# Attention in one core: weighing the values by groups of 8, 8, 8 and 1 key tiles instead of six groups of 4 and one of 1

## Chip, cores and metric

The kernel runs on one core of a Trainium2 chip. The metric is the device time of one execution in microseconds (us). All times below are of the kernel before.

## What is computed

A network of several stages runs over 16 images of 56 x 56 tokens with 32 channels. The change touches one of them, plain softmax attention over the 3136 tokens of an image:

```python
def _L2_attn_ref(input, Wq, Wk, Wv):
    q = jnp.einsum('bsd,ed->bse', input, Wq)
    k = jnp.einsum('bsd,ed->bse', input, Wk)
    v = jnp.einsum('bsd,ed->bse', input, Wv)
    scores = jnp.einsum('bqe,bke->bqk', q, k) / D
    attn = jax.nn.softmax(scores, axis=2)
    return jnp.einsum('bqk,bke->bqe', attn, v)
```

Here there are 16 images, 3136 tokens each, and 32 channels. The other stages (window attention, a triangle product, two mixtures of experts, a state-space layer) keep their code.

## The kernel before, in words

`phase_attn` holds the stage. The keys of an image are cut into 25 tiles of 128 (`KT`), the queries into 7 chunks of 448 (`NCH`, `CH`). For each chunk the scores are made transposed, 128 keys on the partitions and 448 queries along the row, so that the probabilities can be the moving operand of the weighing matmul without a transpose.

Four pieces of work go round:

- **Maxima** (`largest`, L852): for the *next* image, TensorE makes each of the 25 x 7 blocks of scores in the other orientation, f16, into a ring of three PSUM banks (banks 4 to 6, `RING`), and VectorE reduces each to its largest value (L950). After 175 of them the 25 x 128 maxima are negated, turned (`turn`, L858) and stored as two more rows of the queries, by DMA. With 7 sums to add up of the image before (`add_up`, L864) these are the 183 *items* of an image. Item j may only be issued when the read of item j-3 has ended (`ring_free`).
- **Scores** (`score`, L883): f16, two key tiles to a *step* (a pair), so 13 steps to a chunk, the last of one tile. A step fills two of the four PSUM banks 0 to 3. Step s may start when ScalarE has read step s-2, as these two share their banks.
- **Exponentials** (L936): ScalarE turns each step (128 x 896, the last 128 x 448) into f32 probabilities in SBUF.
- **Weighing** (`weigh`, L897): the 128 x 32 values of a key tile are the weights and the 448 columns of probabilities move. Each key tile uses 32 columns of the array, so four tiles (a *unit*) stand side by side, and all units of a chunk add up in bank 7. f32 makes two passes, so a unit of four tiles is 8 matmul instructions in the trace. A chunk has 7 units: six of four tiles and one of one tile. After a chunk, ScalarE copies bank 7 to SBUF (`move`, L928); the next chunk's first weighing waits for that.

TensorE's order is written out in `body`: the scores of unit v+1 stand between the slots of unit v, one item and one score in turn (four slots to a unit), and then unit v is weighed:

```python
for v in range(NCH * UNITS):
    ahead = [(s, k) for s in steps(v + 1) for k in tiles(s)] if v + 1 < NCH * UNITS else []
    for j in range(SIDE):
        if SIDE * v + j >= LATE:
            item(b, u, SIDE * v + j - LATE, more)
        for s, k in ahead[j:j + 1]:
            score(b, u, s, k)
    weigh(b, u, v)
```

The first 12 slots of an image (`LATE`) hold no item, since the next image's keys are still being loaded. The last image has no maxima to make for a next one, so its scores stand alone. Every engine works through its own list in order.

Of the kernel before, what the change touches and what calls it, by code (L numbers as in the profile page):

```python
# [9 lines left out]
ACT = mybir.ActivationFunctionType  # L10
# [3 lines left out]
P = 128  # L14
# [4 lines left out]
CH = 448  # L19
NCH = T // CH  # L20
# [707 lines left out]
def phase_attn(nc, PS, const, keys_d, queries_d, values_d, sigma_d, out_d):  # L728
# [8 lines left out]
    PAIRS = -(-KT // 2)  # L737
    STEPS = NCH * PAIRS
    SIDE = P // C
    UNITS = -(-KT // SIDE)  # L740
# [2 lines left out]
    ITEMS = MAXES + 1 + NCH  # L743
    SUMS_BANK = 7
    LATE = 12
    assert ITEMS % RING == 0 and ITEMS + LATE <= NCH * UNITS * SIDE
    with Phase(nc, "attn") as ph:
        cst = ph.sb("const", [P, const.shape[1]])
# [3 lines left out]
        keys = [ph.sb(f"keys{u}", [ROWS_K, TPAD], F16) for u in range(2)]  # L752
        queries = [ph.sb(f"queries{u}", [ROWS_K, TPAD], F16) for u in range(2)]
        values = [ph.sb(f"values{u}", [P, KT, C]) for u in range(2)]
        probs = ph.sb("probs", [P, 2, 4, 2, CH])
        block_max = ph.sb("block_max", [P, KT, NCH])
        neg = ph.sb("neg", [P, KT])
        token = ph.sb("token", [P, 1])
# [23 lines left out]
        def steps(v):  # L782

            c, m = v // UNITS, v % UNITS
            return [c * PAIRS + p for p in range(2 * m, min(2 * m + 2, PAIRS))]

        def tiles(s):
            p = s % PAIRS
            return range(2 * p, min(2 * p + 2, KT))

        def ring_bank(j):
            return PS[:, RING_BANK + j % RING, :]

        def images(eng, body):

            for b in range(B):
                body(b, b % 2, b < B - 1)

        def first_image(b):
            return isinstance(b, int) and b == 0  # L800
# [40 lines left out]
        @block.tensor  # L841
        def _(pe):
            def ring_free(b, j):
                pe.wait_ge(ring_used, b * ITEMS + j + 1)

            def largest(b, u, n):

                if n == 0:

                    pe.wait_ge(loaded, 2 * LOADED if first_image(b) else b * LOADED + LOADED)  # L850
                ring_free(b, n)
                pe.matmul(ring_bank(n)[:, 0:CH], queries[u][0:PARTS, n // NCH * P:(n // NCH + 1) * P],  # L852
                          keys[u][0:PARTS, n % NCH * CH:(n % NCH + 1) * CH], start=True, stop=True).then_inc(max_ready, 1)

            def turn(b):
                ring_free(b, MAXES)
                pe.wait_ge(neg_ready, b + 1)
                pe.transpose(ring_bank(MAXES)[0:KT, 0:P], neg[:, :], cst[:, at["ident"]]).then_inc(neg_turned, 1)  # L858

            def add_up(b, u, c, j, base):  # L860

                ring_free(base, j)
                pe.wait_ge(sums_moved, b * NCH + c + 1)
                pe.matmul(ring_bank(j)[0:C + 1, 0:CH], combine[:, :], sums[u][:, c * CH:(c + 1) * CH], start=True, stop=True).then_inc(combined, 1)  # L864

            def item(b, u, j, more):

                if more and j < MAXES:
                    largest(b + 1, 1 - u, j)
                elif more and j == MAXES:  # L870
                    turn(b + 1)
                elif more and j < ITEMS and not first_image(b):
                    add_up(b - 1, 1 - u, j - MAXES - 1, j, b + 1)
                elif not more and j < NCH:
                    add_up(b - 1, 1 - u, j, j, b + 1)

            def score(b, u, s, k):
                if k == tiles(s)[0]:
                    if s == 0:
                        pe.wait_ge(rows_stored, b * 32 + 32)  # L880
                    if s >= 2:
                        pe.wait_ge(probs_ready, b * STEPS + s - 1)
                mm = pe.matmul(PS[:, 2 * ((s + u) % 2) + k % 2, 0:CH], keys[u][:, k * P:(k + 1) * P],  # L883
                               queries[u][:, s // PAIRS * CH:(s // PAIRS + 1) * CH], start=True, stop=True)
                if k == tiles(s)[-1]:
                    mm.then_inc(scores_ready, 1)

            def weigh(b, u, v):
                c, m = v // UNITS, v % UNITS
                if m == 0 and not (first_image(b) and c == 0):  # L890
                    pe.wait_ge(sums_moved, b * NCH + c)
                if v == 0:
                    pe.wait_ge(values_loaded[u], (b - u) * 8 + 16)
                pe.wait_ge(probs_ready, b * STEPS + steps(v)[-1] + 1)
                for k in range(SIDE * m, min(SIDE * m + SIDE, KT)):
                    side = slice(C * (k % SIDE), C * (k % SIDE) + C)
                    mm = pe.matmul(PS[side, SUMS_BANK, 0:CH], values[u][:, k, :], probs[:, (c + u) % 2, k // 2 % 4, k % 2, :],  # L897
                                   start=(k < SIDE), stop=(k >= KT - SIDE))
                if m == UNITS - 1:
                    mm.then_inc(sums_ready, 1)  # L900

            def body(b, u, more):
                for s in steps(0):
                    for k in tiles(s):
                        score(b, u, s, k)
                for v in range(NCH * UNITS):
                    ahead = [(s, k) for s in steps(v + 1) for k in tiles(s)] if v + 1 < NCH * UNITS else []
                    for j in range(SIDE):
                        if SIDE * v + j >= LATE:
                            item(b, u, SIDE * v + j - LATE, more)  # L910
                        for s, k in ahead[j:j + 1]:
                            score(b, u, s, k)
                    weigh(b, u, v)

            pe.wait_ge(fixed_loaded, 32)
            pe.wait_ge(cleared, 9)
            for n in range(MAXES):
                largest(0, 0, n)
            turn(0)
            images(pe, body)  # L920
            for c in range(NCH):
                add_up(B - 1, 1, c, NCH + c, B)

        @block.scalar
        def _(act):
            def move(b, u, c):
                act.wait_ge(sums_ready, b * NCH + c + 1)
                act.activation(sums[u][:, c * CH:(c + 1) * CH], PS[:, SUMS_BANK, 0:CH], ACT.Copy).then_inc(sums_moved, 1)  # L928

            def body(b, u, more):  # L930
                for s in range(STEPS):
                    n, c, p = len(tiles(s)), s // PAIRS, s % PAIRS

                    act.wait_ge(scores_ready, b * STEPS + s + 1)
                    bank = 2 * ((s + u) % 2)
                    act.activation(probs[:, (c + u) % 2, p % 4, 0:n, :], PS[:, bank:bank + n, 0:CH], ACT.Exp,  # L936
                                   scale=sigma[:, 0:1]).then_inc(probs_ready, 1)
                    if c > 0 and p == 1:
                        move(b, u, c - 1)
                move(b, u, NCH - 1)  # L940

            act.preload_act_table_set(LN_EXP)
            act.wait_ge(fixed_loaded, 32)
            images(act, body)
# [1678 lines left out]
def hybrid_block(nc, x, ident_d, win_c, ln1_c, tri_c, ln2_c, wf_c, ln_c, attn_c, pick1_c, ffn2_c, mamba_c, wide_c, pick2_c, ffn3_c, out):  # L2623
# [4 lines left out]
    with nc.sbuf_tensor("X", tall, F32) as X, nc.psum_tensor("PS", [P, 8, 512], F32) as PS:  # L2628
# [23 lines left out]
        with nc.sbuf_tensor("N2", tall, F32) as N:  # L2652
            phase_ln(nc, "ln3", X, N, PS, ln_c)
            phase_attn_prep(nc, N, PS, attn_c, keys_d, queries_d, values_d, sigma_d)
        phase_attn(nc, PS, attn_c, keys_d, queries_d, values_d, sigma_d, sums_d)
        phase_attn_add(nc, X, PS, sums_d, inv_d, pick1_c)

# [59 lines left out]
```

## Time and profile before

| what | value |
|---|---|
| time, median of 3 runs | 5964.98 us (5963.15 to 5969.47) |
| the profiled execution's own time | 5962.43 us |
| its span, first to last instruction | 5960.3 us |
| attention: first to last score matmul | 1553.5 to 3547.9 us |
| busy over the whole span | PE 5075.2, DVE 4407.7, ACT 2928.9, POOL 313.1 us |
| maxima reads (L950, DVE) | 2800, 1549.3 us busy |
| exponentials (L936, ACT) | 1456, 1347.3 us busy |
| weighing (L897, PE) | 5600, 750.4 us busy |

How to read it: PE is TensorE, PEld its weight loads, DVE VectorE, ACT ScalarE. Matmuls are pipelined, so the time of one in a row (0.35 us) is longer than the distance from its start to the next start; distances between starts are what counts below. The time in brackets behind a row is how long the engine had been idle before it, and what ended that.

### The profile page before, as it was taken

How to read it: one execution, taken by the hardware profiler on the slowest of the kernel's cores; microseconds unless marked ns; L12 is line 12 of the kernel's file. 1: busy time of each engine (PE TensorE's matmuls, PEld its weight loads, DVE VectorE, ACT ScalarE, POOL GpSimd, SP SyncE). 2: the span in 40 equal slices, each digit the busy share in tenths (PEclk: the TensorE clock that was granted, in tenths of full speed). 3: DMA queues.
4: the chain of work that ended last, by engine and by line, in shares of the span. 5: the costliest groups of instructions: out<-in, count | busy, mean ns of one | idle time of the engine just before them, and what ended most of it. 6: DMA issues, size and time to landing. Idle time of an engine off the chain costs nothing. (4 is left out here: it accounts for less than half of the span.)

```text
span 5960.3 us, 106877 instructions
## 1 busy us (share of the span) xinstructions
PE 5075.2 (85%) x43065; PEld 2316.2 (39%) x43065; DVE 4407.7 (74%) x7274; ACT 2928.9 (49%) x4592; POOL 313.1 (5%) x146
## 2 busy tenths in 40 slices
PE   4767766864999999999999976997999999997698
PEld 2444435631232333332333313443444444443344
DVE  7897775455887888887888814766888888886577
ACT  1323334540476666666666663024666666664300
POOL 0232210000000000000000001001000000001000
PEclk7887888986799999999999997998999999998799
DMA  1000000026000000000000001002111111113101
GB/s 51 2 2 2 2 2 24 22 66 178 1 12 23 20 15 15 14 15 28 15 15 15 15 23 45 0 23 71 28 40 37 37 29 40 34 28 78 39 0 44
DMA packets 59036, 171.08 MB, mean 29 GB/s; under 512 B 33024, under 2 KB 37120, under 8 KB 51968
## 3 DMA queue, kind: packets, MB, share of 16 engines
q1 hardware_dynamic: 57680, 158.13, 10.4%
q10 hardware_dynamic: 912, 6.69, 0.5%
q8 instruction: 321, 5.26, 0.4%
q14 instruction: 123, 1.01, 0.1%
HBM read 97.00 MB, written 67.57 MB: 28 GB/s over the span
## 5 line engine op out<-in xcount | busy, mean ns | idle before, releaser
L950 DVE TENSOR_REDUCE attn_block_max<-PS 128x1 f32<-128x448 f32 x2800 | 1549.3, 618 | 323.5 <-PE PS L852 319.2
L936 ACT ACTIVATE attn_probs<-PS,attn_sigma 128x896 f32<-128x896 f32 (+1 forms) x1456 | 1347.3, 975 | 633.8 <-PE PS L883 633.7
L852 PE MATMUL PS<-attn_keys,attn_queries 96*128 96x448 f16 x2800 | 1011.0, 368 | 74.7 <-DMA attn_queries<-queries_d 61.2
L883 PE MATMUL PS<-attn_queries,attn_keys 98*128 98x448 f16 x2800 | 952.6, 355 | 27.9 <-ACT attn_probs L936 24.1
L897 PE MATMUL PS<-attn_probs,attn_values 128*32 128x448 f32 x5600 | 750.4, 552 | 2.3 <-ACT attn_probs L936 2.3
L852 PEld LDWEIGHTS PS<-attn_keys,attn_queries 96*128 96x128 f16 x2800 | 272.9, 97 | 907.6 <-DVE attn_block_max L950 710.8
L2326 DVE TENSOR_TENSOR mamba_mix<-mamba_ex,mamba_gs 128x896 f32<-128x896 f32 x448 | 486.5, 1086 | 18.8 <-DVE mamba_xs L2305 11.0
L2109 ACT ACTIVATE mamba_ex<-PS 128x448 f32<-128x448 f32 x896 | 438.0, 540 | 113.4 <-PE PS L1960 112.4
L396 PE MATMUL PS<-ffn_xe,ffn_const 128*128 128x448 f32 x896 | 419.7, 552 | 20.9 <-DVE ffn_xe L533 19.8
L883 PEld LDWEIGHTS PS<-attn_queries,attn_keys 98*128 98x128 f16 x2800 | 260.0, 98 | 260.8 <-ACT attn_probs L936 128.5
L533 DVE TENSOR_TENSOR ffn_xe<-N,PS 128x448 f32<-128x448 f32 x448 | 266.7, 619 | 101.4 <-PE PS L387 79.2
L1972 PE MATMUL PS<-mamba_mix,mamba_xe 128*32 128x112 f32 x7168 | 270.0, 264 | 49.9 <-DVE mamba_mix L2326 45.1
L1449 PE MATMUL PS<-win_const,win_probs 128*128 128x128 f32 x1024 | 172.5, 316 | 124.9 <-DVE win_attn_t L1601 116.9
L1960 PE MATMUL PS<-mamba_mov,mamba_stat 128*128 128x448 bf16 x896 | 248.1, 359 | 0.0
L1972 PEld LDWEIGHTS PS<-mamba_mix,mamba_xe 128*32 128x32 f32 x7168 | 172.1, 109 | 171.7 <-issue 103.2
L897 PEld LDWEIGHTS PS<-attn_probs,attn_values 128*32 128x32 f32 x5600 | 121.3, 108 | 288.0 <-issue 262.0
L396 PEld LDWEIGHTS PS<-ffn_xe,ffn_const 128*128 128x128 f32 x896 | 161.0, 191 | 158.5 <-DVE ffn_xe L533 100.8
L1568 POOL TENSOR_TENSOR win_probs<-win_probs,win_inv 113x1568 f32<-113x1568 f32 x64 | 182.8, 2856 | 630.7 <-DVE win_inv L1646 630.7
L434 ACT ACTIVATE ffn_gate_t<-PS 96x448 bf16<-96x448 bf16 x56 | 30.2, 539 | 355.0 <-PE PS L377 355.0
L1449 PEld LDWEIGHTS PS<-win_const,win_probs 128*128 128x128 f32 x1024 | 129.0, 160 | 161.7 <-DVE win_attn_t L1601 147.5
L1551 ACT ACTIVATE win_ot<-PS 128x196 f32<-128x196 f32 x64 | 21.3, 333 | 333.9 <-PE PS L1462 333.9
L1601 DVE TENSOR_TENSOR win_attn_t<-PS,win_rel_mask 128x512 f32<-128x512 f32 x256 | 164.5, 674 | 28.0 <-PE PS L1449 27.6
(293 smaller groups left out, 7230.0 us busy)
## 6 DMA issues: line engine op xcount, KB each, us to landing
mamba_taps<-tokens_d SPq DMA_DIRECT2D x64, 392.0 KB, 6.9
out_d<-mamba_out SPq DMA_DIRECT2D x32, 392.0 KB
mamba_add_val<-out_d SPq DMA_DIRECT2D x16, 784.0 KB, 34.8
attn_keys<-keys_d SPq DMA_DIRECT2D x16, 588.0 KB, 5.2
attn_queries<-queries_d SPq DMA_DIRECT2D x16, 588.0 KB, 7.0
sums_d<-attn_result SPq DMA_DIRECT2D x16, 404.2 KB
values_d<-prep_vt SPq DMA_DIRECT2D x16, 400.0 KB, 4.3
attn_values<-values_d SPq DMA_DIRECT2D x16, 400.0 KB, 7.4
```

What stands on the lines that cost most here:

```text
L396: pe.matmul(acc, cst[:, at["expert"]][:, e * P:(e + 1) * P], xe[:, n % XES, :], start=(e == 0), stop=False).then_inc(mixed, 1)
L533: dve.tensor_tensor(xe[:, n % XES, :], N[:, bass.ds(g, 1), cols].rearrange("p o t -> p (o t)"), PS[:, 2 + n % SPREADS, 0:CH], ALU.mult).th ...
L852: pe.matmul(ring_bank(n)[:, 0:CH], queries[u][0:PARTS, n // NCH * P:(n // NCH + 1) * P], keys[u][0:PARTS, n % NCH * CH:(n % NCH + 1) * CH] ...
L883: mm = pe.matmul(PS[:, 2 * ((s + u) % 2) + k % 2, 0:CH], keys[u][:, k * P:(k + 1) * P], queries[u][:, s // PAIRS * CH:(s // PAIRS + 1) * C ...
L897: mm = pe.matmul(PS[side, SUMS_BANK, 0:CH], values[u][:, k, :], probs[:, (c + u) % 2, k // 2 % 4, k % 2, :], start=(k < SIDE), stop=(k >= ...
L936: act.activation(probs[:, (c + u) % 2, p % 4, 0:n, :], PS[:, bank:bank + n, 0:CH], ACT.Exp, scale=sigma[:, 0:1]).then_inc(probs_ready, 1)
L950: dve.tensor_reduce(block_max[:, n // NCH, n % NCH:n % NCH + 1], ring_bank(n)[:, 0:CH], AX.X, ALU.max).then_inc(ring_used, 1)
L1449: mm = pe.transpose(PS[:, 4 + q % 2, n * P:(n + 1) * P], probs[:, s % DEEP, lanes:lanes + 2, :].rearrange("p h m -> p (h m)"), cst[:, at[" ...
L1960: pe.matmul(PS[:, 5 + d, 0:CH], stat[:, s, d, r, :], mov[:, s, d, r, :], start=True, stop=True).then_inc(S["e_ready"], 1)
L1972: mm = pe.matmul(PS[C * g:C * g + C, 7, r * CHUNK:(r + 1) * CHUNK], xe[:, s, lanes:lanes + C], mix[:, r % 2, d, h, :], start=odd == 0, sto ...
L2109: act.activation(ex[:, r % 2, d].rearrange("p h l -> p (h l)"), PS[:, 5 + d, 0:CH], ACT.Exp).then_inc(S["exp_ready"], 1)
L2326: dve.tensor_tensor(mix[:, r % 2], ex[:, r % 2], g, ALU.mult).then_inc(S["mix_done"], 1)
```

## The change

The units of a chunk are taken two by two, as groups of 8, 8, 8 and 1 key tiles. The scores of a whole group ahead (four steps) stand between 8 slots (4 slots where the group ahead is the lone tile), and then the whole group is weighed, 8 tiles in a row. The probabilities lie in a ring of eight steps, counted on through chunks and images; the buffer is as large as before. ScalarE's copy of the sums moves from behind the second exponential of a chunk to behind the fourth. The PSUM banks are not changed: three for the maxima, four for the scores, one for the sums.

```diff
+    PROBS = 8
+    SLOTS = (8, 8, 4, 8)
+    GROUPS = [[c * UNITS + m for m in (a, a + 1) if m < UNITS] for c in range(NCH) for a in range(0, UNITS, 2)]
...
-        probs = ph.sb("probs", [P, 2, 4, 2, CH])
+        probs = ph.sb("probs", [P, PROBS, 2, CH])
...
-                    mm = pe.matmul(PS[side, SUMS_BANK, 0:CH], values[u][:, k, :], probs[:, (c + u) % 2, k // 2 % 4, k % 2, :],
+                    mm = pe.matmul(PS[side, SUMS_BANK, 0:CH], values[u][:, k, :], probs[:, (b * STEPS + c * PAIRS + k // 2) % PROBS, k % 2, :],
...
             def body(b, u, more):
-                for s in steps(0):
-                    for k in tiles(s):
-                        score(b, u, s, k)
-                for v in range(NCH * UNITS):
-                    ahead = [(s, k) for s in steps(v + 1) for k in tiles(s)] if v + 1 < NCH * UNITS else []
-                    for j in range(SIDE):
-                        if SIDE * v + j >= LATE:
-                            item(b, u, SIDE * v + j - LATE, more)
-                        for s, k in ahead[j:j + 1]:
+                def of(group):
+                    return [(s, k) for v in group for s in steps(v) for k in tiles(s)]
+
+                for s, k in of(GROUPS[0]):
+                    score(b, u, s, k)
+                j = -LATE
+                for i, group in enumerate(GROUPS):
+                    ahead = of(GROUPS[i + 1]) if i + 1 < len(GROUPS) else []
+                    slots = SLOTS[i % len(SLOTS)]
+                    for n in range(slots):
+                        if j >= 0:
+                            item(b, u, j, more)
+                        j += 1
+                        for s, k in ahead[n * len(ahead) // slots:(n + 1) * len(ahead) // slots]:
                             score(b, u, s, k)
-                    weigh(b, u, v)
+                    for v in group:
+                        weigh(b, u, v)
...
-                    act.activation(probs[:, (c + u) % 2, p % 4, 0:n, :], PS[:, bank:bank + n, 0:CH], ACT.Exp,
+                    act.activation(probs[:, (b * STEPS + s) % PROBS, 0:n, :], PS[:, bank:bank + n, 0:CH], ACT.Exp,
                                    scale=sigma[:, 0:1]).then_inc(probs_ready, 1)
-                    if c > 0 and p == 1:
+                    if c > 0 and p == 3:
                         move(b, u, c - 1)
```

**TensorE, around the end of a chunk.** L852 (L855 after the change) is a maximum for the next image, L883 (L886) a score, L897 (L900) a weighing; x4 are four tiles. Before, from the weighing of a chunk's fifth unit on:

```order
L897 MATMUL PS<-attn_probs,attn_values 32x448 x4
L852 MATMUL PS<-attn_keys,attn_queries 128x448
L883 MATMUL PS<-attn_queries,attn_keys 128x448
L852 MATMUL PS<-attn_keys,attn_queries 128x448 x3
L897 MATMUL PS<-attn_probs,attn_values 32x448 x4
L852 MATMUL PS<-attn_keys,attn_queries 128x448
L883 MATMUL PS<-attn_queries,attn_keys 128x448
```

With the change, from the weighing of the units three and four (the second group) on:

```order
L900 MATMUL PS<-attn_probs,attn_values 32x448 x8
L855 MATMUL PS<-attn_keys,attn_queries 128x448 x4
L886 MATMUL PS<-attn_queries,attn_keys 128x448
L900 MATMUL PS<-attn_probs,attn_values 32x448 x8
L855 MATMUL PS<-attn_keys,attn_queries 128x448
L886 MATMUL PS<-attn_queries,attn_keys 128x448
```

The lone score now stands behind all four maxima of its run, and the run behind the last group of 8 is eight maxima and eight scores in turn, where there were four and four between two weighings.

**TensorE, at the start of an image.** The same lines; here of the first image, whose first 12 slots hold no maximum, as those of each image. Before:

```order
L883 MATMUL PS<-attn_queries,attn_keys 128x448 x8
L897 MATMUL PS<-attn_probs,attn_values 32x448 x4
L883 MATMUL PS<-attn_queries,attn_keys 128x448 x4
L897 MATMUL PS<-attn_probs,attn_values 32x448 x4
L883 MATMUL PS<-attn_queries,attn_keys 128x448 x4
L897 MATMUL PS<-attn_probs,attn_values 32x448 x4
L852 MATMUL PS<-attn_keys,attn_queries 128x448
```

With the change:

```order
L886 MATMUL PS<-attn_queries,attn_keys 128x448 x16
L900 MATMUL PS<-attn_probs,attn_values 32x448 x8
L886 MATMUL PS<-attn_queries,attn_keys 128x448 x4
L855 MATMUL PS<-attn_keys,attn_queries 128x448
L886 MATMUL PS<-attn_queries,attn_keys 128x448
```

Sixteen scores instead of eight now stand ahead of an image's first weighing.

## Rows read from the trace of the kernel before

**Rows 1.** Busy time and clock by stretch: PE, PEld, DVE, ACT, POOL, clock, DMA:
```profile
2600.00:2800.00 200.00, 195.72 (x1155) 62.08 (x1153) 167.82 (x304) 140.45 (x158) 0.00 (x0) 1.00 0.04 11
```
**Rows 2.** Waits from 1560 to 3440 us: total, times, longest:
```profile
PE PS L883 <- ACT attn_probs L936: 17.8, 42, 0.7
PE PS L852 <- DMA attn_queries<-queries_d: 2.7, 7, 0.6
```
**Rows 3.** Timeline of one unit: start, us, engine, line, count, idle before:
```profile
3000.75 0.36 PE L852 MATMUL PS<-attn_keys,attn_queries 96*128 96x448 f16 x1
...
3001.15 2.22 DVE L950 TENSOR_REDUCE attn_block_max<-PS 128x1 f32<-128x448 f32 x4 [0.31 <-PE PS L852]
3001.33 0.35 PE L883 MATMUL PS<-attn_queries,attn_keys 98*128 98x448 f16 x1
...
3001.72 1.90 ACT L936 ACTIVATE attn_probs<-PS,attn_sigma 128x896 f32<-128x896 f32 x2 [0.62 <-PE PS L883]
3001.82 0.10 PEld L852 LDWEIGHTS PS<-attn_keys,attn_queries 96*128 96x128 f16 x1 [0.20 <-DVE attn_block_max L950]
...
3002.10 0.35 PE L883 MATMUL PS<-attn_queries,attn_keys 98*128 98x448 f16 x1
...
3002.38 0.96 PE L897 MATMUL PS<-attn_probs,attn_values 128*32 128x448 f32 x8
...
3003.27 0.36 PE L852 MATMUL PS<-attn_keys,attn_queries 96*128 96x448 f16 x1
```
**Rows 4.** Timeline of the run with one score and four maxima:
```profile
3008.32 0.36 PE L852 MATMUL PS<-attn_keys,attn_queries 96*128 96x448 f16 x1
...
3008.72 1.05 PE L852 MATMUL PS<-attn_keys,attn_queries 96*128 96x448 f16 x3
3008.72 4.49 DVE L950 TENSOR_REDUCE attn_block_max<-PS 128x1 f32<-128x448 f32 x8 [0.31 <-PE PS L852]
...
3009.40 0.10 PEld L852 LDWEIGHTS PS<-attn_keys,attn_queries 96*128 96x128 f16 x1 [0.59 <-DVE attn_block_max L950]
3009.70 0.16 PEld L897 LDWEIGHTS PS<-attn_probs,attn_values 128*32 128x32 f32 x8 [0.20 <-ACT attn_probs L936]
...
3010.59 0.36 PE L852 MATMUL PS<-attn_keys,attn_queries 96*128 96x448 f16 x1
```
**Rows 5.** Timeline, PE: lone-tile weighing of one chunk, and of the next:
```profile
3012.23 0.94 PE L897 MATMUL PS<-attn_probs,attn_values 128*32 128x448 f32 x2
3013.10 0.36 PE L852 MATMUL PS<-attn_keys,attn_queries 96*128 96x448 f16 x1
...
3029.63 0.94 PE L897 MATMUL PS<-attn_probs,attn_values 128*32 128x448 f32 x2
```
**Rows 6.** Timeline: maxima alone, ahead of the first image:
```profile
1456.04 14.44 DVE L950 TENSOR_REDUCE attn_block_max<-PS 128x1 f32<-128x448 f32 x27 [13.27 <-PE PS L852]
```
**Rows 7.** Timeline, last image, scores alone: exponentials, and a score that waits:
```profile
3449.85 3.70 ACT L936 ACTIVATE attn_probs<-PS,attn_sigma 128x896 f32<-128x896 f32 x4
3450.91 0.11 PEld L883 LDWEIGHTS PS<-attn_queries,attn_keys 98*128 98x128 f16 x2 [1.16 <-ACT attn_probs L936]
```
**Rows 8.** Timeline: an item that waits for VectorE, with a score behind it:
```profile
3440.31 0.27 PE L858 MATMUL PS<-attn_const,attn_neg 128*25 128x128 f32 x1 [1.28 <-DVE attn_neg L953]
...
3440.42 0.35 PE L883 MATMUL PS<-attn_queries,attn_keys 98*128 98x448 f16 x1
...
3440.81 1.01 ACT L936 ACTIVATE attn_probs<-PS,attn_sigma 128x896 f32<-128x896 f32 x1 [1.12 <-PE PS L883]
```
**Rows 9.** Timeline, PE: the stage's end, four tiles and one weighed in a row:
```profile
3548.61 1.69 PE L897 MATMUL PS<-attn_probs,attn_values 128*32 128x448 f32 x10 [0.39 <-ACT attn_probs L936]
3550.23 0.56 PE L864 MATMUL PS<-attn_sums,attn_combine 128*33 128x448 f32 x1
```
**Rows 10.** Timeline, PE, last image: lone-tile weighing of two chunks in a row:
```profile
3469.28 0.94 PE L897 MATMUL PS<-attn_probs,attn_values 128*32 128x448 f32 x2
...
3482.80 0.94 PE L897 MATMUL PS<-attn_probs,attn_values 128*32 128x448 f32 x2
```

## Prediction

> **What bounds the kernel now.** I read three views in this order. First the busy time by stretch, to see which engine fills the attention stage: in a stretch of 200 us TensorE is busy 195.7, VectorE 167.8, ScalarE 140.5, at the full granted clock [rows 1]. TensorE is the bound; VectorE has a sixth left. Then the waits: over 1880 us of the stage TensorE lost 17.8 us to exponentials and 2.7 us to loads [rows 2]. Then the timeline, since only distances between starts show what TensorE's order costs. A unit of eight f16 matmuls and one weighing takes 3003.27 - 3000.75 = 2.52 us [rows 3]. Eight f16 starts lie in 3002.10 - 3000.75 = 1.35, so a step is 0.19 (the first one behind a weighing 0.20). From the last score to the weighing are 0.28, from there to the next f16 start 0.89. A weighing so takes 1.17 out of the f16 stream. With one tile instead of four it takes 0.87 instead of 0.89 [rows 5]: the four tiles run side by side, and it is the visit that costs.
>
> A chunk is five units of 2.52, the run with one score, 2.27 [rows 4], and the unit with the lone tile, 2.51: 17.4 in all, and 3029.63 - 3012.23 = 17.40 says the same [rows 5].
>
> **What the change saves.** Weighing 8 tiles in one visit leaves out one way in and out. At the end of the stage four tiles and one stand in a row: from the start to the next matmul 3550.23 - 3548.61 = 1.62 [rows 9], so the second set of tiles added 1.62 - 0.87 = 0.75. I take 0.75, the only row of such a case; it has one tile in the second set, and I take four to cost the same, since they do in the first. The bounds: 0.75, and 0.89, if the second set pays its way in again. A visit with 8 tiles is then 0.28 + 0.89 + 0.75 = 1.92. Two visits were 2 x 1.17 = 2.34, and where one fell out there is now an ordinary step of 0.19: 2.34 - 1.92 - 0.19 = 0.23 saved for each of three mergers in a chunk, 0.69 us.
>
> **What it costs.** Between two visits TensorE now issues eight maxima and eight scores. Unhindered that is 0.20 + 14 x 0.192 = 2.89 from the first start to the last. Two rings hold it back, and neither grew.
>
> *The maxima's three banks.* The first maximum's read starts 0.40 after its matmul (3008.72 - 3008.32) and frees its bank for the load of the fourth one 0.68 after that (3009.40 - 3008.72) [rows 4]. Reads in a row are 0.53 apart: (14.44 - 0.62) / 26 [rows 6]. With four maxima to a visit this was just enough: the fourth load came 0.1 late and was hidden [rows 3]. The eighth maximum needs the fifth read: 0.40 + 4 x 0.53 + 0.68 = 3.20 from the start of the run, and the last score follows at 3.40. That is 0.51 over the unhindered 2.89. During the visit VectorE has three reads to catch up and then idles, as it did, but that time can't be stored: the ring holds three.
>
> *The scores' four banks.* A step's exponential starts 0.39 after its second score [rows 3]; exponentials are (3.70 - 1.00) / 3 = 0.90 apart, and a bank is free again 3450.91 - 3449.85 = 1.06 after the start [rows 7]. In the run of 8 the first pair is done at 0.58, so the exponentials start at 0.97 and 1.87, the fourth pair may start at 2.93, and its second score stands at 3.32. Alone this would hold the run by 0.43. The two waits run side by side from the same start, so the larger counts: 0.51. In the kernel before, only two pairs stood between visits, and the visit hid the exponentials.
>
> An item that waits holds back the scores behind it: a turn waited 1.28 us, with ScalarE idle for 1.12 us and the next score behind the turn [rows 8]. *The run before the lone score* now has four maxima and then the score: 0.40 + 0.68 + 0.20 = 1.28 to the last start, where the load of the last maximum, and with it the run's end, stood at 3009.40 - 3008.32 = 1.08 [rows 4]: 0.2 more.
>
> The Trainium skill, page TensorEngine Tiling, section Performance Considerations, warns that tiling the array speeds up TensorE but not the emptying of PSUM; the three reads' pace here is of that kind, and the sum would be the same by it.
>
> A whole chunk now: two runs of 8 with a visit of 8, 2 x (3.40 + 0.28 + 1.64) = 10.64; the short run with one, 1.28 + 1.92 = 3.20; a run of 8 with the lone tile, 3.40 + 0.28 + 0.87 = 4.55. Sum 18.4 against 17.4: **+1.0 us a chunk**.
>
> *Edges of an image.* Its start has 16 scores alone where it had 8. Four pairs alone take: exponentials at 0.59 and 1.49, the fourth pair at 2.55, its second score at 2.75, where two pairs took 0.59; less the 0.77 that these scores cost anyway, +1.4. In the last chunk two runs of 8 still carry maxima (+1.02), the mergers save 0.69, the short run costs 0.2, and the turn now stands right behind three maxima and waits longer by about 0.5: with the 1.4, +2.4. For the first chunk I take a whole chunk's +1.0: its first run is paced by the exponentials and its last one by the reads; the 2.7 us of loading in all [rows 2] that its longer start may cover are left out. The moved copy of the sums costs nothing: in the run before, the fourth exponential ends about when the lone tile is weighed; without that cover it would be one exponential, 0.9 a chunk.
>
> *The last image* has scores alone, 13.52 a chunk [rows 10]. Now: two groups of 2.75 + 0.28 + 1.64 = 4.67, one score with a visit 1.92, four pairs with the lone tile 3.90: 15.2, so +1.7 and, for banks that come late behind the lone score, some 0.1: 7 x 1.8 = 12.6.
>
> **Sum.** 15 images x (6 x 1.0 + 2.4) = 126, and 13: **+139 us**. Against the profiled execution's own 5962.4 this is 6101; the median is 2.6 above that one, so I forecast 6104 for the median. VectorE, ScalarE and the queues do the same work as before; no DMA is added or moved past another.
>
> **Rivals.**
> - *Only the visits count, and the run isn't held.* 112 chunks x 0.69 = 77 us less, 5888. It holds if the reads free a bank sooner than I take: at 0.40 instead of 0.68 after a read's start the run would be longer by 0.23 only, and the balance turns there. For it: VectorE has 32 us in 200 to spare. Against it: the 0.68 and the 0.59 of waiting stand in a row [rows 4], and ScalarE's ring alone would still take 0.43. The rule is that of the page TensorEngine Tiling of the Trainium skill, section Key Properties: changing the tiling mode drains TensorE, so fewer changes are better; the trace agrees that a change has a price, and the forecast has it as its saving. Chance 0.05.
> - *Gain and stall cancel*, if a run is held by 0.2 to 0.25: within 12 us of now. Chance 0.02.
> - *The reads free their banks a little earlier*, and ScalarE's 0.43 sets the run: 3 x 105 x 0.08 = 25 less, 6079. Chance 0.13.
> - *The second set pays its way in*: 0.14 more for each merger, 3 x 112 x 0.14 = 47, so 6151. For it: no row shows four tiles behind four. Chance 0.1.
> - That the change isn't done as told is excluded by the order of the instructions.
>
> **How the numbers follow.** The forecast has 0.7. Its own uncertainty is that of the edges, some 15 us either way. The range takes in the case below and the one above: 6072 to 6152. A measurement tells 0.2%, 12 us, from no change. Slower by more than that: 0.7 + 0.13 + 0.1 = 0.93; same 0.02; faster 0.05.
>
> **What would show it.** In the profile after: weighings of 16 instructions that take about 1.64 to the next f16 start (1.78 in the case above); runs of 8 that take about 3.4 from the first maximum to the last score, with idle PE before L855 for VectorE and before L886 for ScalarE; chunks of 18.4; VectorE and ScalarE less busy in 200 us than now. Runs of 2.9 and chunks of 16.7 would prove me wrong.

## The result, and the profile after

The changed kernel takes 6140.5 us (6137.1 to 6143.0, four runs) against 5964.1 us: 1.0294 times the time before, 95% interval 1.0276 to 1.0312. The forecast was 6104, with a range of 6072 to 6152. So the direction holds, and 36 us of the 176 are missing from the sum. Where they are, and whether the runs of 8 are held by what the prediction names, is the question of the experiments.

A run of 8 in the profile after, from the timeline (start, us, engine, line, count, idle before; L855 is a maximum, L886 a score, L900 the weighing):

```profile
3005.13 0.36 PE L855 MATMUL PS<-attn_keys,attn_queries 96*128 96x448 f16 x1
...
3005.53 4.34 DVE L959 TENSOR_REDUCE attn_block_max<-PS 128x1 f32<-128x448 f32 x8 [0.99 <-PE PS L855]
...
3006.11 3.83 ACT L945 ACTIVATE attn_probs<-PS,attn_sigma 128x896 f32<-128x896 f32 x4 [1.50 <-PE PS L886]
...
3006.74 0.10 PEld L855 LDWEIGHTS PS<-attn_keys,attn_queries 96*128 96x128 f16 x1 [0.35 <-DVE attn_block_max L959]
...
3007.16 0.10 PEld L886 LDWEIGHTS PS<-attn_queries,attn_keys 98*128 98x128 f16 x1 [0.33 <-ACT attn_probs L945]
...
3008.33 0.10 PEld L855 LDWEIGHTS PS<-attn_keys,attn_queries 96*128 96x128 f16 x1 [0.17 <-DVE attn_block_max L959]
...
3008.54 0.35 PE L886 MATMUL PS<-attn_queries,attn_keys 98*128 98x448 f16 x1
...
3008.82 1.71 PE L900 MATMUL PS<-attn_probs,attn_values 128*32 128x448 f32 x16
...
3010.46 0.74 PE L855 MATMUL PS<-attn_keys,attn_queries 96*128 96x448 f16 x3
```

The run takes 3008.54 - 3005.13 = 3.41 us, forecast 3.40. TensorE waits in it by turns for a bank of the maxima and for a bank of the scores. The visit with 8 tiles takes 3010.46 - 3008.82 = 1.64 to the next f16 start, as forecast: the second set adds 0.75 and doesn't pay its way in again [rows 3, 9]. VectorE has idled 0.99 before the run (0.31 before) and ScalarE 1.50 (0.62 before) [rows 3]: the time that the longer visit takes from them isn't made good.

The lone-tile weighings of two chunks in a row, full chunks of an image in the middle and chunks of the last image (timeline, PE):

```profile
3017.36 0.94 PE L900 MATMUL PS<-attn_probs,attn_values 128*32 128x448 f32 x2
...
3035.80 0.56 PE L900 MATMUL PS<-attn_probs,attn_values 128*32 128x448 f32 x1
...
3634.93 0.94 PE L900 MATMUL PS<-attn_probs,attn_values 128*32 128x448 f32 x2
3650.24 0.94 PE L900 MATMUL PS<-attn_probs,attn_values 128*32 128x448 f32 x2
```

18.44 us a full chunk, against 17.40 [rows 5]; 15.31 in the last image, against 13.52 [rows 10]. The forecasts were 18.4 and 15.3. Busy time and clock by stretch (PE, PEld, DVE, ACT, POOL, clock, DMA), first of the 200 us that stand in [rows 1], then of most of the stage, and last the same of the kernel before:

```profile
2600.00:2800.00 200.00, 187.62 (x1008) 57.27 (x1000) 138.58 (x256) 124.68 (x139) 0.00 (x0) 0.96 0.08 21
1580.00:3400.00 1820.00, 1721.33 (x9487) 537.75 (x9485) 1334.86 (x2454) 1165.95 (x1302) 0.00 (x0) 0.97 0.05 15
```

```profile
1580.00:3400.00 1820.00, 1768.25 (x10315) 554.01 (x10313) 1475.13 (x2670) 1261.63 (x1416) 0.00 (x0) 1.00 0.06 16
```

No engine is fuller than before: of 1820 us TensorE is busy 1721 against 1768, VectorE 1335 against 1475, ScalarE 1166 against 1262. (The 200 us hold the ends of two images now and held one before, so they can't be set side by side.) And the granted clock is 0.97 where it was 1.00, which the prediction had not looked for.

**Where the 176 us lie.** From the first to the last score matmul the stage takes 1549.9 to 3721.9, 2172.0 us, against 1994.4 before: 177.6 more. The 75 full chunks (chunks two to six of 15 images) have 75 x 1.04 = 78 of it, the last image 7 x 1.8 = 13. The image edges have the rest, 87; forecast 15 x 3.4 = 51. So the 36 us sit at the edges. The passage from one image to the next there, timeline, PE:

```profile
2508.55 0.94 PE L900 MATMUL PS<-attn_probs,attn_values 128*32 128x448 f32 x2
2509.43 0.93 PE L886 MATMUL PS<-attn_queries,attn_keys 98*128 98x448 f16 x4
2511.08 0.55 PE L886 MATMUL PS<-attn_queries,attn_keys 98*128 98x448 f16 x2 [0.72 <-ACT attn_probs L945]
...
2513.77 0.55 PE L886 MATMUL PS<-attn_queries,attn_keys 98*128 98x448 f16 x2 [0.35 <-ACT attn_probs L945]
2514.67 1.83 PE L886 MATMUL PS<-attn_queries,attn_keys 98*128 98x448 f16 x4 [0.35 <-ACT attn_probs L945]
2516.43 2.46 PE L900 MATMUL PS<-attn_probs,attn_values 128*32 128x448 f32 x16
2518.83 0.93 PE L886 MATMUL PS<-attn_queries,attn_keys 98*128 98x448 f16 x4
...
2522.05 1.71 PE L900 MATMUL PS<-attn_probs,attn_values 128*32 128x448 f32 x16
```

and the same stretch by fours of microseconds:

```profile
2508.00:2512.00 4.00, 2.93 (x11) 0.59 (x10) 1.14 (x2) 2.47 (x4) 0.00 (x0) 1.00 0.27 49
2512.00:2516.00 4.00, 2.96 (x10) 0.58 (x10) 0.00 (x0) 3.88 (x5) 0.00 (x0) 0.82 0.99 268
2516.00:2520.00 4.00, 3.95 (x23) 0.97 (x21) 0.02 (x1) 2.13 (x3) 0.00 (x0) 0.75 0.53 191
2520.00:2524.00 4.00, 3.52 (x25) 1.15 (x26) 2.29 (x4) 3.17 (x4) 0.00 (x0) 1.00 0.00 0
```

Sixteen scores stand alone; from 2511 on TensorE issues a pair every 0.9 us and waits 0.35 before each. Then the clock falls from 2.4 to 1.2 GHz, and the first visit lasts 2518.83 - 2516.43 = 2.40 us instead of 1.64. Every image start but the first has such a stretch; before, there was none between 1580 and 3400 us.

The clock also falls in the last chunk of nine of the 14 images from the second to the fifteenth, behind the turn (L861, L858 before). Two last chunks, from lone tile to lone tile: one that ends at the 2508.55 above, with a fall, and one without; and a stretch of each:

```profile
2485.35 0.94 PE L900 MATMUL PS<-attn_probs,attn_values 128*32 128x448 f32 x2
...
2499.49 0.27 PE L861 MATMUL PS<-attn_const,attn_neg 128*25 128x128 f32 x1 [1.86 <-DVE attn_neg L962]
...
2761.54 0.94 PE L900 MATMUL PS<-attn_probs,attn_values 128*32 128x448 f32 x2
...
2775.68 0.27 PE L861 MATMUL PS<-attn_const,attn_neg 128*25 128x128 f32 x1 [1.86 <-DVE attn_neg L962]
...
2783.09 0.94 PE L900 MATMUL PS<-attn_probs,attn_values 128*32 128x448 f32 x2
```

```profile
2500.00:2504.00 4.00, 4.00 (x19) 0.85 (x18) 0.57 (x3) 0.63 (x1) 0.00 (x0) 0.62 0.04 9
2760.00:2784.00 24.00, 22.01 (x111) 6.62 (x111) 18.17 (x34) 11.38 (x13) 0.00 (x0) 1.00 0.01 2
```

A last chunk of the kernel before:

```profile
2414.26 0.94 PE L897 MATMUL PS<-attn_probs,attn_values 128*32 128x448 f32 x2
...
2435.93 0.94 PE L897 MATMUL PS<-attn_probs,attn_values 128*32 128x448 f32 x2
```

They take 23.20, 21.55 and, before, 21.67 us: the fall costs 1.65, and without it the last chunk is no longer than before, where the prediction had 1.0 more. The turn waits longer, 1.86 against 1.28 [rows 8], but three scores that stood in its run before are gone.

So the clock's share of the 87 us can be estimated. Behind the turns it is 9 x 1.65 = 15. At the image start shown, the prediction's paces put the first visit at 0.59 + 5 x 0.90 + 1.06 + 0.20 + 0.28 = 6.63 us after the first score; it began after 7.00 and was 0.76 longer than 1.64, so 1.1 in all. From its first score to its lone tile this image takes 21.2, and the mean from the second image to the fifteenth is 22.0 (17.1 before): some 1.9 an image, 27 us, if what the others take beyond this one is the clock as well. Together that is some 42, and leaves 45 for the edges at the full clock, where 51 were forecast.

### The profile page after: what moved, and what is told of

It is laid out like the page before. It is cut to its first block and busy times, and to the rows that moved or that the text cites. A ratio compares the mean times of both kernels' runs of the same rounds, so it can differ in the third digit from the quotient of the medians.

```text
span 6135.0 us, 106877 instructions
## 1 busy us (share of the span) xinstructions
PE 5181.7 (84%) x43065; PEld 2352.1 (38%) x43065; DVE 4384.0 (71%) x7274; ACT 2935.4 (48%) x4592; POOL 313.3 (5%) x146
## 5 line engine op out<-in xcount | busy, mean ns | idle before, releaser
L959 DVE TENSOR_REDUCE attn_block_max<-PS 128x1 f32<-128x448 f32 x2800 | 1525.3, 616 | 506.9 <-PE PS L855 506.9
L855 PE MATMUL PS<-attn_keys,attn_queries 96*128 96x448 f16 x2800 | 997.4, 370 | 88.9 <-DMA attn_queries<-queries_d 58.2
L886 PE MATMUL PS<-attn_queries,attn_keys 98*128 98x448 f16 x2800 | 972.5, 365 | 77.5 <-ACT attn_probs L945 56.5
L900 PE MATMUL PS<-attn_probs,attn_values 128*32 128x448 f32 x5600 | 709.0, 568 | 0.0
L855 PEld LDWEIGHTS PS<-attn_keys,attn_queries 96*128 96x128 f16 x2800 | 262.9, 97 | 829.4 <-DVE attn_block_max L959 693.5
L886 PEld LDWEIGHTS PS<-attn_queries,attn_keys 98*128 98x128 f16 x2800 | 259.6, 98 | 396.0 <-ACT attn_probs L945 289.1
L900 PEld LDWEIGHTS PS<-attn_probs,attn_values 128*32 128x32 f32 x5600 | 159.3, 111 | 353.0 <-issue 299.3
L979 DVE COPY attn_result<-PS 33x448 f32<-33x448 f32 x112 | 69.1, 617 | 167.9 <-PE PS L867 156.0
```

The lines of the kernel that those rows point to most:

```text
L959: dve.tensor_reduce(block_max[:, n // NCH, n % NCH:n % NCH + 1], ring_bank(n)[:, 0:CH], AX.X, ALU.max).then_inc(ring_used, 1)
```

## The experiments

My theory: a run of 8 is as long as the slower of two rings of PSUM banks makes it, which wait side by side (maxima 3.40, scores 3.32); the visits do save 0.23 a merger; the missing 36 us are a clock that falls while TensorE waits for exponentials in an image's first scores. Rivals: the two waits add up; only one ring counts; a visit of 8 tiles is dear in itself; the edges are long for another reason.

### Taking the rings away, one by one

Three kernels leave out work so that a ring comes round sooner: the exponentials of 336 of 448 columns, three quarters of the reading for the maxima, or both. The fourth does both to the kernel before.

```diff
+            pool.memset(probs[:, :, :, :], 1.0).then_inc(probs_cleared, 1)
...
-                    act.activation(probs[:, (b * STEPS + s) % PROBS, 0:n, :], PS[:, bank:bank + n, 0:CH], ACT.Exp,
+                    act.activation(probs[:, (b * STEPS + s) % PROBS, 0:n, 0:CH // 4], PS[:, bank:bank + n, 0:CH // 4], ACT.Exp,
...
-                dve.tensor_reduce(block_max[:, n // NCH, n % NCH:n % NCH + 1], ring_bank(n)[:, 0:CH], AX.X, ALU.max).then_inc(ring_used, 1)
+                dve.tensor_reduce(block_max[:, n // NCH, n % NCH:n % NCH + 1], ring_bank(n)[:, 0:CH // 4], AX.X, ALU.max).then_inc(ring_used, 1)
```

**The exponentials alone.** Expected:

> The changed kernel with exponentials of 112 of each 448 columns (three quarters of the exponentials are left out; the other probabilities stay 1.0). Two rings alone theory (they wait side by side, the maxima's is the longer): a full chunk stays at 18.44 us and a run of 8 at 3.40, as the reads of the maxima still set it. Rival, the two waits add up: the idle time before scores goes and 3 x 0.27 with it, so a chunk of about 17.6. Edges: the scores alone at an image's start no longer wait, so by the clock theory the granted clock stays at 1.00 there and the first chunk of an image falls from 17.9 to 19.2 to about 13.6; by the rival that the longer edges have nothing to do with the exponentials, low-clock stretches stay. Whole time about 6035.

Measured: 6055.3 us, one run. Two lone-tile weighings in a row, timeline, PE, and the stage's clock by stretch:

```profile
2657.70 0.94 PE L901 MATMUL PS<-attn_probs,attn_values 128*32 128x448 f32 x2
2676.13 0.94 PE L901 MATMUL PS<-attn_probs,attn_values 128*32 128x448 f32 x2
```

```profile
1580.00:3400.00 1820.00, 1743.67 (x9810) 494.13 (x9808) 1381.77 (x2545) 598.41 (x1348) 0.00 (x0) 1.00 0.05 15
```

A full chunk stays at 18.43: the waits for exponentials were in the shadow of the maxima's ring and do not add up. The clock is back at 1.00 with the same order of instructions: no image start has a fall, and two of 3.4 us are left, both behind a turn. So at the image starts it was TensorE's waiting for exponentials that let it fall. The whole time is 20 us over what I expected: the image starts became so short that TensorE now waits 18.2 us, in 14 images, for the next image's loads, a wait that I had not counted.

**The maxima alone.** Expected:

> The changed kernel with each maximum taken over 112 of 448 columns (three quarters of the reading of the maxima are left out). Two rings side by side: the scores' ring alone holds a run of 8 at 3.32 and the short run falls by 0.34, so a full chunk of 17.86. Rival, the waits add up: 18.44 - 3 x 0.22 - 0.34 = 17.4. Rival, only the maxima's ring counts: runs of 2.89 and a chunk of 16.5. Edges and their low-clock stretches stay, as the exponentials are as before.

Measured: 6012.0 us, one run. Timeline, PE: two lone-tile weighings, and the first maximum and last score of a run of 8:

```profile
2617.85 0.94 PE L900 MATMUL PS<-attn_probs,attn_values 128*32 128x448 f32 x2
2635.70 0.94 PE L900 MATMUL PS<-attn_probs,attn_values 128*32 128x448 f32 x2
...
2710.99 0.36 PE L855 MATMUL PS<-attn_keys,attn_queries 96*128 96x448 f16 x1
...
2714.32 0.35 PE L886 MATMUL PS<-attn_queries,attn_keys 98*128 98x448 f16 x1
```

17.85 a chunk and 3.33 a run, where 17.86 and 3.32 were worked out. So the scores' ring by itself would hold the run almost as long: one more bank for the maxima alone should bring no more than this, though no run had one. The falls at the image starts stay, as expected, with a clock of 0.98 in the stage; behind the turn, where TensorE now waits 0.8 us at most, there is none.

**Both, and both in the kernel before.** Expected:

> The changed kernel with both left out, three quarters of the reading of the maxima and of the exponentials. Theory: nothing holds the runs of 8, 2.89 each; two runs with a visit of 8 (9.63), the short run 0.93 + 1.93, a run with the lone tile 4.04: a chunk of 16.53. Rival, the visit of 8 itself or the longer runs on TensorE cost more: over 17.1.

> The kernel before with the same two left out. Theory: a chunk falls only from 17.40 to 17.09, as there TensorE hardly waits, and so lies 0.56 above the changed kernel's with both left out: this is the saving of the three mergers (0.69, less 0.16 for the lone score behind the maxima). Rival, merging saves nothing: no difference between the two.

Measured: 5806.2 and 5864.3 us, one run each. The lone-tile weighings of the changed kernel and of the kernel before, each with both left out (timeline, PE):

```profile
2622.19 0.94 PE L901 MATMUL PS<-attn_probs,attn_values 128*32 128x448 f32 x2
2638.71 0.94 PE L901 MATMUL PS<-attn_probs,attn_values 128*32 128x448 f32 x2
```

```profile
2639.95 0.94 PE L898 MATMUL PS<-attn_probs,attn_values 128*32 128x448 f32 x2
2657.03 0.94 PE L898 MATMUL PS<-attn_probs,attn_values 128*32 128x448 f32 x2
```

16.52 against 17.08: with nothing to hold it, the grouping is 0.56 us a chunk shorter, and the whole kernel 58 us, in which the clock has a part (it falls five times in the stage of the kernel before and twice in the changed one). The saving is real. The kernel before hardly cares (17.40 to 17.08), the changed one gives back 1.92. That a visit of 8 is dear in itself is excluded.

### The image edges

The first chunk of each image unit by unit, as before; the other six in groups:

```diff
-    SLOTS = (8, 8, 4, 8)
-    GROUPS = [[c * UNITS + m for m in (a, a + 1) if m < UNITS] for c in range(NCH) for a in range(0, UNITS, 2)]
+    SLOTS = (4,) * UNITS + (8, 8, 4, 8) * (NCH - 1)
+    GROUPS = [[v] for v in range(UNITS)] + [[c * UNITS + m for m in (a, a + 1) if m < UNITS] for c in range(1, NCH) for a in range(0, UNITS, 2)]
```

> The changed kernel with the first chunk of each image weighed unit by unit, as before, and groups of 8 in the other six: two pairs of scores stand ahead of an image's first weighing, not four. Clock theory: TensorE no longer waits through a long stretch of scores at an image's start, the granted clock stays at 1.00 in the stage, the first chunk falls to about 15.4 and the last one stays at 26.3, so 26 us for the edges' own work and some 30 for the clock: about 6085. Rival, the low clock comes from something else at the turn of an image (the maxima's turn, the loads): the low stretches stay, and the time falls by 26 to about 6114. Full chunks stay at 18.44.

Measured: 6085.1 us, ratio to before 1.0204 (1.0188 to 1.0219): 55 us under the changed kernel, as expected. The clock in the stage:

```profile
1580.00:3400.00 1820.00, 1727.66 (x9781) 545.34 (x9778) 1379.12 (x2532) 1197.33 (x1340) 0.00 (x0) 1.00 0.05 15
```

With half the scores ahead of an image's first visit the clock stays up but for three falls of 3.4 us, one at an image start and two behind a turn. By the prediction's kind of sum 26 of the 55 us are the shorter start itself; the other 29 go with the low clock. How the 55 split is worked out, and only a part can be read: the last chunks, whose order is not changed, take 23.20 us in two images instead of nine, 7 x 1.65 = 12 us. That the falls at image starts and the long waiting for exponentials there come and go together is shown here and with the exponentials cut.

**The lone score.** Behind the first maximum of its run again, not behind the fourth:

```diff
-                        for s, k in ahead[n * len(ahead) // slots:(n + 1) * len(ahead) // slots]:
+                        for s, k in ahead[-(-n * len(ahead) // slots):-(-(n + 1) * len(ahead) // slots)]:
```

> The changed kernel with the lone score behind the first maximum of its run, as in the kernel before, in place of behind the fourth. Theory: the run then ends with the fourth maximum, whose bank sets its time, so 0.2 less in each chunk with maxima: a chunk of 18.24 and 21 us less, about 6119. Rival, the score only fills time in which VectorE is waited for later: no change.

Measured: 6126.0 us (1.0274, 1.0258 to 1.0290), 14.5 less where 21 were expected. The chunk behaves as expected:

```profile
2600.68 0.94 PE L900 MATMUL PS<-attn_probs,attn_values 128*32 128x448 f32 x2
2618.93 0.94 PE L900 MATMUL PS<-attn_probs,attn_values 128*32 128x448 f32 x2
```

18.25, 0.19 less, which would be 20 us over 105 chunks. In the traces the stage, from first to last score, is 18.7 us shorter (2153.3 against 2172.0) but begins 7.1 us later (1557.0 against 1549.9). So most of what is missing lies ahead of the stage, in code that is the same; why that took longer is not shown.

### A version by the theory

Two orders that keep runs short enough for both rings. `x7_fold` merges only the lone tile with the unit ahead of it; `x8_order` merges nothing and moves maxima so that the run with the lone score has two of them, ISI (its expectation says three), where it had four. Both keep the ring of eight steps, move ScalarE's copy back behind the second exponential, and write the order of a chunk as strings (I is an item, S a score, one string between two visits):

```diff
+    ORDER = ('ISIISSSII', 'ISISISISI', 'ISIISSSI', 'ISISSSII', 'ISSSSIII', 'ISI', 'ISSISISI')
+    GROUPS = [[c * UNITS + m for m in group] for c in range(NCH) for group in ((0,), (1,), (2,), (3,), (4,), (5,), (6,))]
...
+                    for what in ORDER[i % len(ORDER)]:
```

The above is `x8_order`; `x7_fold` has groups of units 0 to 4 one by one and (5, 6), with the strings IISISSISI, ISISSIISI, IIISSSISI, IISSISSI, SSIIISSISI, ISISISSI.

> A version by the theory: one merger only, the lone tile with the fourth unit of its chunk's second half (groups of 4, 4, 4, 4, 4 and 5 tiles), runs no longer than ten f16 matmuls, and maxima and scores in an order in which no bank is late. A visit is saved and no ring holds: a chunk of 17.33 against 17.40 before, 13.2 against 13.5 in the last image, image starts 1 us shorter: some 30 us under the kernel before, 5932. Rival, any merger costs more in held banks than it saves: at or above 5964.

> No merger, the kernel before with only its order of maxima and scores changed, so that the run with the lone score has three maxima in place of four and no bank is late. Theory: the 0.3 us that this run waited for VectorE are gone, a chunk of 17.23 and image starts 0.7 shorter: some 35 us under the kernel before, 5929. Rival, the wait moves to another run: 5964.

Measured: 5973.3 us (1.0020, 1.0011 to 1.0029) and 5964.0 us (1.0004, 0.9995 to 1.0013). Both expectations missed in the whole time, though the chunks came out as worked out. A visit with five tiles in `x7_fold`, then two lone-tile weighings in `x8_order`:

```profile
2610.73 1.69 PE L900 MATMUL PS<-attn_probs,attn_values 128*32 128x448 f32 x10
2628.08 1.69 PE L900 MATMUL PS<-attn_probs,attn_values 128*32 128x448 f32 x10
```

```profile
2630.97 0.94 PE L900 MATMUL PS<-attn_probs,attn_values 128*32 128x448 f32 x2
2648.19 0.94 PE L900 MATMUL PS<-attn_probs,attn_values 128*32 128x448 f32 x2
```

17.35 and 17.22, against 17.40. The gain was lost at the image starts. The waits of `x8_order` (total, times, longest):

```profile
PE PS L855 <- DMA attn_queries<-queries_d: 25.7, 14, 2.3
```

It was 2.7 us in the kernel before [rows 2] and is 31.5 in `x7_fold`. In `x8_order` the clock falls at seven of these image starts, too, and a first chunk takes 19.1 us on average, against 17.1 before. The first maxima now come sooner than the loads of the next image's keys and queries. These are issued only when the sums of the image that holds the buffers have been moved, though the buffers are free with its last score. So the loads were let go there:

```diff
+                if after is not None:
+                    sp.wait_ge(scores_ready, after * STEPS + STEPS)
                 sp.dma_start(keys[u][0:PARTS, 0:T], keys_d[one].rearrange("o c t -> (o c) t")).then_inc(loaded, 16)
...
+                if after is not None:
+                    sp.wait_ge(sums_moved, after * NCH + NCH)
                 sp.dma_start(values[u][:, :, :].rearrange("p k v -> p (k v)"), values_d[one].rearrange("o p n -> (o p) n")).then_inc(values_loaded[u], 16)
...
-                    sp.wait_ge(sums_moved, b * NCH + NCH)
-                    load(b + 2, u)
+                    load(b + 2, u, b)
```

> x8_order with the next but one image's keys and queries loaded as soon as the last score of the image that holds the buffers is made, not when its sums are moved (the values as before). Theory: the 25.7 us for which TensorE waited for these loads in x8_order go, and with them the low-clock stretches at image starts; image starts of 14.9 us, chunks still 17.21: about 5931. Rival, the order itself makes the image starts longer: no change, 5964.

> Control: the kernel before with the earlier loads alone. Theory: it waited only 2.7 us for them, so 3 us less, 5960, within what can be told from no change. Rival, the loads are worth more than the order: well under 5950.

> x7_fold with the earlier loads. Theory: its 31.5 us of waiting for loads go, image starts of 14.3 us, chunks still 17.34, last image 13.17 a chunk: about 5932. Rival, the merger is what lengthened the image starts: no change, 5973.

| kernel | median, us | ratio to before | 95% interval |
|---|---|---|---|
| order and earlier loads (x9) | 5926.2 | 0.9952 | 0.9939 to 0.9966 |
| earlier loads alone (x10) | 5953.3 | 0.9996 | 0.9987 to 1.0005 |
| lone tile folded in, and earlier loads (x11) | 5928.0 | 0.9958 | 0.9945 to 0.9972 |

All three within 7 us of what was expected. TensorE waits no more for these loads in the first, its clock falls once in the stage instead of seven times, and its chunks are the same:

```profile
2612.04 0.94 PE L903 MATMUL PS<-attn_probs,attn_values 128*32 128x448 f32 x2
2629.25 0.94 PE L903 MATMUL PS<-attn_probs,attn_values 128*32 128x448 f32 x2
```

The order alone and the loads alone change nothing that can be told; together they are half a per cent. The first and the third can't be told apart. Both beat the kernel before and the changed one.

## Why the prediction came out as it did

- **What bounds the kernel before**: TensorE, with no stalls worth naming. Borne out by x4: most reads and exponentials taken away, a chunk loses only 0.32 of 17.40.
- **The saving**, 0.69 a chunk for three mergers at 0.23: right. The visit of 8 takes the 1.64 that was put together from a row with one tile in the second set; x3 against x4 gives 0.56, and there the run with the lone score is 0.17 longer with that score behind the four maxima (1.22 against 1.05 us to the visit), 0.73 together.
- **The maxima's three banks**, run of 3.40: right, 3.41. **The scores' four banks**, 3.32 alone and in the shadow: right, 3.33 in x2, and x1 shows the shadow.
- **Full chunks**, +1.0: +1.04. **The moved copy of the sums**, nothing: no weighing waits for it.
- **The last image**, 13: 13.6 in sum, but not as seven equal chunks: its first is 4.9 longer, five are 1.8 longer, and the last is 0.4 shorter. That the sum fits is in part luck.
- **The edges**, +1.0 for the first chunk and +2.4 for the last, 51 us in 15 images: 87 by the trace. This is the term that was mis-sized. The step behind it took every duration from rows at the granted clock of 1.00 and kept that clock for the new, longer stretch of scores alone and for the turn; there the clock fell, and visits and matmuls at 1.2 GHz took some 42 us by the estimate above. With the changed kernel's order, or nearly so, and without the long waits for exponentials the clock hardly fell (x1, x5). The rest of the term was off as well: at the full clock the last chunk is 0.1 shorter, not 1.0 longer, and the first chunk some 3.0 longer by the same estimate, not 2.4. These two misses partly cancel, which is luck. So is it that the time lies within the range: its upper end, 6152, came from the rival of the second set and held nothing for the clock.
- **The rivals**: that only the visits count is refuted as long as reads and exponentials are whole, and becomes true when they are cut (x3). The rule of the Trainium skill behind it (TensorEngine Tiling, Key Properties: changing the mode drains the engine) is borne out so far as a change has a price, 0.23 us for each merger; it was not what bound. That the reads free their banks earlier is refuted by the run of 3.41, and that the second set pays its way in by the row of 1.64. The time of the last one, 6151, was near the measured one for another reason.

## What to carry to other kernels

Longer runs between two visits ask more of the rings (a deeper ring was not run here): count for every ring what the last member of the run waits for (latency of the first read, plus so many paces, plus the release), and compare it with the unhindered run, before counting what the merger saves. An engine that has spare time on the average can still set the run, if it can't work ahead. And if an order is made tighter, look at which load becomes the next to be late, and at the clock wherever the bound engine now waits in small pieces.

## What the runs showed of the hardware that was not expected

The granted clock fell from 2.4 to 1.2 GHz 24 times between the first and the last score, 15 times at an image's start and nine times behind a turn. What TensorE did before it fell at an image's start: a pair of matmuls every 0.9 us, with 0.35 us of idle time ahead of each pair and none longer than 0.72 us. At the turn it had waited once for 1.86 us; in five images it waited as long there and the clock did not fall, and no run shows what made the difference. In `x8_order` the clock fell at image starts where TensorE waited for loads, up to 2.3 us. The stage's mean in the changed kernel was 0.97 against 1.00.

The Trainium skill, page TensorE: Matmul & The Clock Gate, Part 1: The HAM clock gate, tells of another kernel whose TensorE idles so briefly and so often between groups of matmuls, as its PSUM banks are cycled through, that the clock goes to and fro. The trace agrees: of the four stretches of 4 us shown above for an image start, the two in which the fall lies were granted 0.82 and 0.75, and the ones on either side 1.00.
